# Source one-hots of three chunks in one VectorE comparison, in two alternating sets

**Profiler page.** One profiled execution on the slowest core, in us unless ns is written; L12 is line 12 of the kernel. 1 busy time (PEld: TensorE's weight loads), 2 busy tenths in 40 slices (PEclk: granted clock), 3 DMA queues, 4 the chain that ended last, 5 costly groups with the idle time before them and its releaser, 6 DMA issues. The chain is left out here.

```text
span 5381.1 us, 92692 instructions
## 1 busy us (share of the span) xinstructions
PE 4030.1 (75%) x24382; PEld 2923.9 (54%) x24433; DVE 2385.9 (44%) x6349; ACT 1466.6 (27%) x3183; POOL 580.8 (11%) x667
## 2 busy tenths in 40 slices
PE   3888754997899996544628288079897889979999
PEld 1444433664785883323416155079793349947776
DVE  6988878887102111731405021520304655633333
ACT  2566714775101013000102032020000014423333
POOL 1000002000000000045362701000002110000000
PEclk9999956887998999756759599589998989989999
DMA  2111211231430430010101111244340000010000
GB/s 91 44 70 74 94 31 47 88 91 67 150 143 28 168 137 3 8 37 12 40 8 39 10 46 39 106 168 157 112 178 30 0 0 1 0 23 12 12 12 24
DMA packets 134062, 322.83 MB, mean 60 GB/s; under 512 B 47723, under 2 KB 85135, under 8 KB 119466
## 3 DMA queue, kind: packets, MB, share of 16 engines
q1 hardware_dynamic: 117742, 300.20, 16.0%
q0 software_dynamic: 14000, 10.47, 1.3%
q10 hardware_dynamic: 2224, 11.01, 0.5%
HBM read 246.14 MB, written 76.96 MB: 60 GB/s over the span
## 5 line engine op out<-in xcount | busy, mean ns | idle before, releaser
L504 DVE TENSOR_SCALAR hot_key<-col_iota,edge_key,neg_group 128x625 bf16<-128x625 int16 x1104 | 461.8, 441 | 0.0
L539 PE MATMUL ps<-hot_key,hot_src 128*126 128x512 bf16 (+1 forms) x2208 | 431.4, 314 | 40.6 <-DVE hot_key L504 10.4
L2169 POOL DMA_INDIRECT fetched<-node_table,src_idx x384 | 387.4, 1009 | 123.5 <-issue 123.5
L1326 PE MATMUL ps<-gnn_u_thirds,near 125*128 125x256 bf16 x3000 | 334.3, 274 | 22.3 <-issue 22.3
L539 PEld LDWEIGHTS ps<-hot_key,hot_src 128*126 128x126 bf16 x2208 | 213.1, 135 | 250.3 <-DVE hot_key L504 171.9
L1326 PEld LDWEIGHTS ps<-gnn_u_thirds,near 125*128 125x128 bf16 x3000 | 329.5, 141 | 25.7 <-issue 24.3
L2274 PE MATMUL ps<-xnT,ew 128*128 (+2 forms) x640 | 204.2, 475 | 172.8 <-issue 111.4
L2274 PEld LDWEIGHTS ps<-xnT,ew 128*128 128x128 f32 x640 | 130.3, 210 | 240.9 <-issue 137.1
L2308 PE MATMUL ps<-table_thirds,src_hot 125*128 125x168 bf16 x1536 | 135.1, 245 | 155.7 <-issue 153.6
L502 DVE TENSOR_SCALAR hot_src<-col_iota,src_low 128x125 bf16<-128x125 int16 x828 | 211.7, 256 | 58.9 <-PE ps L539 49.6
L2776 PE MATMUL ps<-prod,v_apart 125*99 125x512 f32 x416 | 201.2, 640 | 40.6 <-DVE prod L2654 40.6
(11 more groups left out here) (535 smaller groups left out, 7145.0 us busy)
## 6 DMA issues: line engine op xcount, KB each, us to landing
near<-adjacency SPq DMA_DIRECT2D x80, 1562.5 KB, 6.5
adjacency<-counts SPq DMA_DIRECT2D x125, 312.5 KB, 2.2
own_in<-own_rows SPq DMA_DIRECT2D x34, 512.0 KB, 3.8
expert_rows<-rows_y SPq DMA_DIRECT2D x100, 125.0 KB
pair_in<-high_rows SPq DMA_DIRECT2D x34, 256.0 KB, 4.8
pair_in<-low_rows SPq DMA_DIRECT2D x34, 256.0 KB, 5.6
agg0a_adj<-adjacency SPq DMA_DIRECT2D x5, 1562.5 KB
spare<-adjacency SPq DMA_DIRECT2D x5, 1562.5 KB, 9.5
```

What stands on the lines that cost most here:

```text
L504: nc.vector.tensor_scalar(hot_key[:, j, :], col_iota[:], edge_key[:, ds(chunk, 1)], neg_group[:, ds(group, 1)], ALU.subtract, ALU.is_equal ...
L539: last = nc.tensor.matmul(sums[:, b:e], hot_src[:, j, :], hot_key[:, j, b:e], start=False, stop=True, skip_group_check=True)
L1326: last = nc.tensor.matmul(ps[:, j, 0:width], lead_tiles[BUF[j]][:, k, :], parts.thirds[:, k, i, :], start=(k == 0 and i == 0), stop=(k == ...
L2169: pool.indirect_dma_start(out=fetched[:, q, j, :], out_offset=None, in_=node_table, in_offset=bass.IndirectOffsetOnAxis(ap=src_idx[:, q, j ...
```

**Timings so far.**

- median of 3 runs: 5381.67 us (5380.85 to 5387.15)
- profiled execution: 5382.79 us, span 5381.1 us
- mean granted TensorE clock: 0.862 (1.00 in the build)
- build, first to last matmul: about 77 to 682 us
- DVE busy from 160 to 682 us: 465.38 of 522 us
- PE busy in the same stretch: 419.98 us
- ACT busy in the same stretch: 349.30 us
- source comparisons (L502): 828, mean 256 ns
- key comparisons (L504): 1104, mean 441 ns
- matmuls of chunks (L539): 2208, mean 314 ns

**Task.**

```python
N = 3125; E = 100000
src = jax.random.randint(..., (100000,), 0, 3125, jnp.int32)
dst = jnp.minimum((3125 * jax.random.uniform(..., (100000,)) ** 2.0).astype(jnp.int32), 49999)
_o = jnp.argsort(dst, stable=True)          # edges sorted by destination
src = src[_o]; dst = dst[_o]

def gcn_conv(h, W, src, dst, n):
    deg = jax.ops.segment_sum(ones, dst, num_segments=n)
    dinv = jnp.where(deg > 0, jax.lax.rsqrt(deg), 0.0)
    msgs = (h @ W)[src] * (dinv[src] * dinv[dst])[:, None]
    return jax.ops.segment_sum(msgs, dst, num_segments=n)
```

**Change tried.** Three comparisons per run, each of one chunk's source number (a scalar per partition) with the column numbers, become one tensor-tensor comparison of 3 x 125 elements. Both of its operands are new 16-bit copies: the source numbers, each repeated 125 times, and the column numbers, repeated for three chunks. It is issued ahead of the run's first key. The three sources have two sets of buffers, chosen by the lowest bit of the run's number at run time, on DVE and on TensorE; the key buffers stay single. ACT's source gets a buffer of its own.

```diff
--- before.py
+++ after.py
@@ -27,6 +27,7 @@
 E = 100000
 CHUNKS = 782
 RUN = 4
+THREE = RUN - 1
 CHUNKS_PAD = CHUNKS + RUN
 GW = T * 25
 HEADS = 8
@@ -435,7 +436,10 @@
                 def q(name, shape, dt=F32):
                     return build.enter_context(nc.sbuf_tensor(name, shape, dt))
 
-                hot_src = q("hot_src", [128, RUN, P + 1], BF16)
+                hot_src = q("hot_src", [128, 2 * THREE, P + 1], BF16)
+                act_src = q("act_src", [128, P + 1], BF16)
+                iota16 = q("col_iota16", [128, P], FP16)
+                src16 = q("src_low16", [128, CHUNKS_PAD], FP16)
                 hot_key = q("hot_key", [128, RUN, GW], BF16)
                 counts = q("counts", [128, TG, GW])
                 degree_part = q("degree_part", [T, N])
@@ -481,12 +485,18 @@
                             values[2] & 0xFFFF,
                             values[3] & 0xFFFF)
 
+                def half_of(run):
+                    return nc.s_assert_within(run & 1, 0, 1, skip_runtime_bounds_check_because="it is one bit")
+
                 @block.vector
                 def _(dve):
                     nc.vector.memset(counts[:], 0.0).then_inc(prepared, 1)
                     nc.vector.memset(hot_src[:], 1.0).then_inc(prepared, 1)
+                    nc.vector.memset(act_src[:], 1.0).then_inc(prepared, 1)
                     nc.vector.memset(over_bias[:], -EXACT).then_inc(prepared, 1)
-                    dve.wait_ge(prepared, 3)
+                    nc.vector.tensor_copy(iota16[:], col_iota[:, 0:P]).then_inc(prepared, 1)
+                    nc.vector.tensor_copy(src16[:], src_low[:]).then_inc(prepared, 1)
+                    dve.wait_ge(prepared, 6)
                     with dve.Fori(0, T) as tile:
                         for k in range(TG):
                             group = tile * TG + k
@@ -494,13 +504,15 @@
                             with dve.Fori(0, runs) as i:
                                 for j in range(RUN):
                                     chunk = nc.s_assert_within(
-                                        first + i * RUN + j, 0, CHUNKS_PAD - 1, skip_runtime_bounds_check_because=(
+                                        first + i * RUN + j, 0, CHUNKS_PAD - RUN + j, skip_runtime_bounds_check_because=(
                                             "a group's runs end with its last chunk, or a run after the first"))
                                     n = before + i
                                     dve.wait_ge(hot_used, n * RUN + (j + 1))
-                                    if j < RUN - 1:
-                                        nc.vector.tensor_scalar(hot_src[:, j, 0:P], col_iota[:, 0:P],
-                                                                src_low[:, ds(chunk, 1)], None, ALU.is_equal)
+                                    if j == 0:
+                                        nc.vector.tensor_tensor(
+                                            hot_src[:, ds(half_of(n) * THREE, THREE), 0:P],
+                                            src16[:, ds(chunk, THREE)].unsqueeze(2).to_broadcast([128, THREE, P]),
+                                            iota16[:].unsqueeze(1).to_broadcast([128, THREE, P]), ALU.is_equal)
                                     nc.vector.tensor_scalar(hot_key[:, j, :], col_iota[:], edge_key[:, ds(chunk, 1)],
                                                             neg_group[:, ds(group, 1)], ALU.subtract,
                                                             ALU.is_equal).then_inc(hot_ready, 1)
@@ -532,11 +544,15 @@
                                                  start=True, stop=True, skip_group_check=True)
                             with pe.Fori(0, runs) as i:
                                 for j in range(RUN):
+                                    if j < THREE:
+                                        sources = hot_src[:, ds(half_of(before + i) * THREE + j, 1), :].rearrange("p a c -> p (a c)")
+                                    else:
+                                        sources = act_src[:]
                                     pe.wait_ge(hot_ready, (before + i) * RUN + (j + 1))
                                     if j == RUN - 1:
                                         pe.wait_ge(act_hot_ready, before + i + 2)
                                     for b, e in ((0, 512), (512, GW)):
-                                        last = nc.tensor.matmul(sums[:, b:e], hot_src[:, j, :], hot_key[:, j, b:e],
+                                        last = nc.tensor.matmul(sums[:, b:e], sources, hot_key[:, j, b:e],
                                                                 start=False, stop=True, skip_group_check=True)
                                     last.then_inc(hot_used, 1)
 
@@ -545,7 +561,7 @@
 
                 @block.scalar
                 def _(act):
-                    act.wait_ge(prepared, 3)
+                    act.wait_ge(prepared, 6)
                     act.sem_inc(group_out, TG)
                     for k in range(TG):
                         act.sem_inc(stored[k], 16)
@@ -562,7 +578,7 @@
                                                  bias=src_low[:, ds(chunk, 1)], scale=-1.0).then_inc(squared, 1)
                             act.wait_ge(squared, before + i + 1)
                             act.wait_ge(hot_used, (before + i) * RUN + RUN)
-                            nc.scalar.activation(hot_src[:, RUN - 1, 0:P], apart_sq[:], ACT.Relu,
+                            nc.scalar.activation(act_src[:, 0:P], apart_sq[:], ACT.Relu,
                                                  bias=ones[:, 0:1], scale=-1.0).then_inc(act_hot_ready, 1)
                         return upto
 
```

**Forecast.** DVE was taken to bound groups of many runs, and a cycle through other engines to close as late in two-run groups. Comparison saving, TensorE's register work and preparations gave 5381.7 - 5 + 10 + 1 = 5388 us, range 5365 to 5410.

**Outcome.** Slower: a run takes 0.84% more time than it did.

| | before | after |
|---|---|---|
| median, runs taken side by side | 5386.28 us (5380.85 to 5389.73) | 5431.21 us (5426.48 to 5434.05) |
| ratio | | 1.0084, 95% interval 1.0073 to 1.0095 |
| span of the profiled execution | 5381.1 us | 5428.7 us |
| first opening matmul to that of the last group | 76.85 to 680.19 us | 77.90 to 722.86 us |
| DVE, both comparisons, busy | 673.5 us | 566.1 us |

Of the 47.6 us between the two profiled spans, 42.7 us lie in the build (722.86 - 680.19). All other stages together give the rest, 5 us, about the scatter of single runs. The last row of the table adds the busy time of the comparisons' two lines.

The account below looks back on a forecast made before the run.

Parts of the forecast that it names:

- The wide comparison runs at one column a cycle and saves 0.05 us per run, 5 us in all: DVE's source comparison: 375 columns at 1.04 ns, 0.46 us against 0.51 us per run, about 5 us of 14 us counting.
- The way to a faster kernel, two columns a cycle: DVE's comparison with 16-bit operands: 0.35 us, saving 0.2 us more per run, time about 5360 us; chance of faster 0.20.
- TensorE's register operations cost about 0.1 us in some 100 groups, 10 us: TensorE's weight addresses: six operations of 52 ns per run, partly hidden behind the array, adding 10 us through groups' first runs.
- the two-run cycle: In groups of two runs, from one group's opening matmuls to the next: 4.39 us, through engines other than DVE.
- The choice adds register work on DVE at the run's edge: DVE's choice of buffer set at the run's edge: extra register work, with no size of its own in the sum.
- In two-run groups TensorE waits for ACT's copy of the counts, and DVE is not alone in setting the pace: Two-run groups: TensorE waits for ACT's copy, which comes behind the first run's matmuls; the cycle is 4.39 us.
- DVE sets the pace of the long loops, with three comparisons less to issue it gets shorter: First groups, many runs each: DVE paces a run at 2.00 us, and the wide comparison saves 0.05 us of it.
- Three more preparations cost 1 us: Three more preparations for the new comparison add about 1 us to the kernel.

**Why the prediction was wrong.**

**The main cause.** The change chooses one of two buffer sets by a register, on both engines, and this register work stands in the hand-over between VectorE (DVE) and TensorE. With only TensorE's address computed and nothing else changed, the kernel took 5410.07 us against 5385.00; its build grew by 20.9 us. DVE's choice adds 19.6 us of build: the build grew by 14.6 us with the wide comparison and DVE's choice, and shrank by 5.0 us with the wide comparison alone (in both of these kernels TensorE reads constant sources at a fixed address in place of the real ones). These three give 35.5 us, and about 7 us more come where both choices meet in the first 20 groups. The change as a whole took 5431.21 us against 5386.28, and 42.7 us of it are in the build; the forecast had 6 us in all.

**"The wide comparison runs at one column a cycle and saves 0.05 us per run, 5 us in all": the duration and the total held, the way to the total did not.** It took 553 ns for 375 columns, 0.55 us forecast. Alone it shortened the loop of the first group from 1.90 to 1.87 us a run, 0.03 and not 0.05, and the build by 5.0 us, its preparations included. Most of this, 3.7 us, came from the groups of about two runs, where the forecast expected little. So the agreement in the total is in part luck, and no difference in the kernel's time could be measured (5388.11 against 5385.00). The way to a faster kernel, two columns a cycle, did not come about. The Trainium skill, VectorE: DVE Perf Modes, section "What auto-detection actually checks", asks for a step of +1 or -1 on every 16-bit tensor for that rate; the source operand repeats each element, a step of 0, and the trace agrees, with 553 ns where 0.35 us was the forecast for the double rate.

**"TensorE's register operations cost about 0.1 us in some 100 groups, 10 us": the step that failed.** The forecast was right to put these operations into the two-run cycle, and too small in their size. The 0.052 us of one recorded operation was taken as its price, six were counted in a run, and most of it was thought to be hidden behind the array. The trace has only four records in a run (32 ns once, 55 ns three times). But the first of them begins 0.04 us after the key is ready, so nothing hides it: the weights load 0.24 us after the key instead of 0.06, and between a group's opening matmuls and its first chunk 0.74 to 0.78 us pass instead of 0.54. Alone it lengthened the two-run cycle from 4.39 to 4.57 us and the build by 20.9 us.

**"The choice adds register work on DVE at the run's edge": named, and given no price. It was worth as much again.** From TensorE's first chunk to DVE's next source comparison it takes 0.88 us instead of 0.71, again behind the wait, and the build grew by 19.6 us.

**"In two-run groups TensorE waits for ACT's copy of the counts, and DVE is not alone in setting the pace": the path was wrong.** The profile names ACT's copy as what ended TensorE's idle time, but the copy ended 0.11 to 0.26 us ahead of the opening matmuls in two groups in a row, and they followed the last chunk after 0.54 us both times; TensorE's own sequencer fills this link. What binds is a circuit of TensorE and DVE: DVE waits for the release of the run's first key buffer, and its second run feeds the matmuls that close the group. It was 4.39 us before, with no room on DVE. The wide comparison alone made the cycle 4.36 us, DVE's choice with it 4.53, TensorE's address alone 4.57, and the change 4.71. The groups from the 21st on, 79 of 105 of them of two runs, hold 28.1 us of the 42.7.

**"DVE sets the pace of the long loops, with three comparisons less to issue it gets shorter": wrong once both chains are there.** The first group went from 1.90 to 2.03 us a run (the 2.00 us of the forecast were read in the fifth group, before the change). With TensorE's address fixed it was 1.87, with TensorE's register address alone 1.90. Only together do source comparison (0.46 us, where a single one put 0.17 us ahead of the first key), first key (0.44), TensorE's hand-over (0.24) and DVE's restart (0.89) exceed DVE's own work. The wide comparison's place ahead of the first key belongs to this circuit, but the loss does not need it: with three separate comparisons and both register addresses the loop took 1.98 us a run, by another circuit, and the build was 52.4 us longer than before.

**"Three more preparations cost 1 us": held.** From DVE's first to its last preparation 4.18 us pass instead of 3.20, and the first opening matmul starts 1.05 us later.

What is not settled: the last 5 us between the profiled spans lie outside the build, and no run here tells them from scatter. The 7 us of the first 20 groups were followed to their circuit in the first group alone.

**What to carry to other kernels.**

A buffer chosen by a register is paid where the register operation stands against the wait, on both sides of the hand-over: look in the built program for the operation that carries the wait, and take the price from the distance between ready and start, not from the operation's own duration. Before calling an engine free in a cycle, add up each closed circuit through the buffers' releases. The releaser that the profile names is no proof: here it named ACT's copy, while the distance stayed 0.54 us whether the copy had ended 0.11 or 0.26 us before. A variant in which one engine's work alone gets shorter tells more; the wide comparison alone took 0.03 us off a cycle in which DVE was thought to have room. A gain of 0.03 us per run does not pay for a second buffer set that costs about 0.35 us in a two-run group.

**What was not expected of the hardware.**

Two recorded register operations of 32 and 55 ns delay TensorE's weight load by 0.18 us, twice their own time. And the same attention stage took 286.0 us at a granted clock of 1.00 (in the run with the wide comparison alone), 296.0 us at 0.96 (before and after) and 338 us at 0.84 (with both register addresses and three comparisons), though its instructions are the same; the last of these is 42 us more than before, which a reader of the total time alone would put down to the build. Why the clock differed is open.
